# Six buffers of sorted rows over attention's memory, loads in two parts, gating on VectorE, new engine orders in the attention steps

### What does this kernel compute?

```python
h = _layernorm(x) * (1 + ca) + sa
x = x + ga * _L0_attn_ref(h, w_dq, w_uq, w_dkv, w_ukv, w_out)
h = _layernorm(x) * (1 + cb) + sb
x = x + gb * _L0_ffn_ref(h, Wg, W0a, b0a, W0b, b0b, W1a, b1a, W1b, b1b)

def _L0_ffn_ref(x, ...):
    top_expert = jnp.argmax(softmax(x @ Wg.T), axis=-1)
    out0 = gelu(x @ W0a.T + b0a) @ W0b.T + b0b
    out1 = relu(x @ W1a.T + b1a) @ W1b.T + b1b
    return where(top_expert == 0, out0, out1)
```

### Which lines change?

The buffers of attention and of its weights are now allocated so that their memory is given back before the expert stage, and six tile buffers are laid over it in place of two. A tile's rows come in two loads, the part g (256 words of a row) first, the residual, gate and row number after it. VectorE multiplies by the gate, GpSimd only adds the residual. ScalarE copies both parts of the down weights, the second one later. A Gelu on one element stands ahead of the stage. In attention's steps the parts stand in another order on TensorE, ScalarE, VectorE and GpSimd, and some of them work one batch later. The declarations that only change their allocator are left out here.

```diff
@@ -86,14 +86,6 @@
-        xs = sb("xs", [P, XR * TT, D])
...
@@ -108,42 +100,12 @@
-        p_all = sb("p_all", [P, 2 * TJ * ROW])
-        p0 = p_all[:, 0:NH * S].rearrange("p (h s) -> p h s", h=NH)
...
@@ -155,6 +117,49 @@
+        attention = ctx.enter_context(ExitStack())
+
+        def early(name, shape, dt=F32):
+            return attention.enter_context(nc.sbuf_tensor(name, shape, dt))
+
+        XR = 8
+        qs, ks = ([early(f"{side}{i}", [RM, NH, S], BF16) for i in range(3)] for side in ("qs", "ks"))
+        xs = early("xs", [P, XR * TT, D])
...
+        p_all = early("p_all", [P, NH * (S + P)])
...
@@ -178,16 +183,14 @@
         sign = flat[1][0:NB, 4 * D:6 * D].rearrange("p (r d) -> p r d", d=D)
 
 
-
-        with ExitStack() as attention:
-            qs, ks = ([attention.enter_context(nc.sbuf_tensor(f"{side}{i}", [RM, NH, S], BF16)) for i in range(3)]
-                      for side in ("qs", "ks"))
+        attention.close()
+        TILES = 6
         up_w = [sb(f"up_w{i}", [P, KT, FE * P], F32R) for i in range(2)]
         down_w = [sb(f"down_w{i}", [P, FE, D], F32R) for i in range(2)]
         hid_hi, hid_lo = sb("hid_hi", [P, FE, TS], F32R), sb("hid_lo", [P, FE, TS], F32R)
         hid = sb("hid", [P, FE, TS])
         g_hi, g_lo = sb("g_hi", [P, KT, TS], F32R), sb("g_lo", [P, KT, TS], F32R)
-        tile_rows = [p_all[:, i * TJ * ROW:(i + 1) * TJ * ROW].rearrange("p (j w) -> p j w", w=ROW) for i in range(2)]
+        tile_rows = [sb(f"tile_rows{i}", [P, TJ, ROW]) for i in range(TILES)]
 
 
         x_in0, x_in1, weights_in, mod_in, mod_rest_in = (sem(n) for n in
@@ -216,14 +219,14 @@
             "st1 mv1 ve1 rs1 st2 mv2 ve2 rs2".split())
         total_done, total_ready, bits_ready, mask_ready, gap_ready = (sem(n) for n in
             "total_done total_ready bits_ready mask_ready gap_ready".split())
-        tile_in0, tile_in1, tg_done, g_hi_ready, g_lo_ready, up_w_hi, up_w_lo, down_w_hi, down_w_lo = (sem(n) for n in
-            "tile_in0 tile_in1 tg_done g_hi_ready g_lo_ready up_w_hi up_w_lo down_w_hi down_w_lo".split())
+        tg_done, g_hi_ready, g_lo_ready, up_w_hi, up_w_lo, down_w_ready = (sem(n) for n in
+            "tg_done g_hi_ready g_lo_ready up_w_hi up_w_lo down_w_ready".split())
         up_done, gelu_done, hid_ready, hid_hi_ready, hid_lo_ready, down_part, down_done = (sem(n) for n in
             "up_done gelu_done hid_ready hid_hi_ready hid_lo_ready down_part down_done".split())
-        y_ready, y_gated, out_ready, row_of_ready, out_stored = (sem(n) for n in
-            "y_ready y_gated out_ready row_of_ready out_stored".split())
+        y_ready, y_gated, out_ready, row_of_ready = (sem(n) for n in "y_ready y_gated out_ready row_of_ready".split())
+        g_in, rest_in, out_stored = ([sem(f"{n}{i}") for i in range(TILES)] for n in ("g_in", "rest_in", "out_stored"))
         x_in, rows_in, last_in, put = (x_in0, x_in1), (rows_in0, rows_in1), (last_in0, last_in1), (sorted0, sorted1)
-        q_in, k_in, tile_in = (q_in0, q_in1), (k_in0, k_in1), (tile_in0, tile_in1)
+        q_in, k_in = (q_in0, q_in1), (k_in0, k_in1)
 
 
         splits = [(wdkv[0][:], wdkv[1][:], wdkv_raw), (wuk[0][:], wuk[1][:], wuk_raw), (wuv[0][:], wuv[1][:], wuv_raw),
@@ -357,7 +360,6 @@
 
             def step(at):
                 load_maxima(at(3))
-                load_last_gate(at(4))
                 rest_of_weights(at(0))
                 stack_q(at(1), 0)
                 stack_q(at(1), 1)
@@ -367,23 +369,35 @@
                 stack_k(at(1), 2)
                 store_mod_rows(at(1))
                 load_rows(at(3))
+                load_last_gate(at(4))
                 prefetch_x(at(-2))
 
             pipeline(step)
 
-            def load_tile(i):
+            def tile_source(i):
+                return sorted_dram[i * TS:(i + 1) * TS, :].rearrange("(j p) w -> p j w", p=P)
+
+            def load_g(i):
 
                 if i >= NT:
                     return
-                wait(sp, out_stored, 16 * TJ * (i - 1))
-                sp.dma_start(tile_rows[i % 2], sorted_dram[i * TS:(i + 1) * TS, :].rearrange("(j p) w -> p j w", p=P)
-                             ).then_inc(tile_in[i % 2], 16)
+                k = i % TILES
+                wait(sp, out_stored[k], 16 * TJ * (i // TILES))
+                sp.dma_start(tile_rows[k][:, :, 0:D], tile_source(i)[:, :, 0:D]).then_inc(g_in[k], 16)
+
+            def load_rest(i):
+
+                k = i % TILES
+                sp.dma_start(tile_rows[k][:, :, D:ROW], tile_source(i)[:, :, D:ROW]).then_inc(rest_in[k], 16)
 
             for n in range(2):
                 sp.wait_ge(put[n], 16 * NB)
+            load_g(0)
             for i in range(NT):
-                load_tile(i)
-            sp.wait_ge(out_stored, 16 * TJ * NT)
+                load_g(i + 1)
+                load_rest(i)
+            for i in range(NT - TILES, NT):
+                sp.wait_ge(out_stored[i % TILES], 16 * TJ * (i // TILES + 1))
 
         @block.tensor
         def _(pe):
@@ -397,7 +411,7 @@
             READERS = {
                 "T1": ((h32_ready, 1, 1),), "Q": ((q1_ready, 1, 1), (qr_ready, 1, 1)), "CKV": ((ckv_ready, 1, 1),),
                 "K": ((k1_ready, 1, 1), (kr_ready, 1, 1)), "V": ((v_ready, 1, 1),), "MT": ((mt_ready, 1, 1),),
-                "PVa": ((o_ready, 2, 1),), "PVb": ((o_ready, 2, 2),), "OT0": ((attn_ready, 2, 1),), "OT1": ((attn_ready, 2, 2),),
+                "PVa": ((o_ready, 2, 1),), "PVb": ((o_ready, 2, 2),), "OT0": ((attn_ready, 2, 2),), "OT1": ((attn_ready, 2, 1),),
                 "AT": ((a_hi_ready, 1, 1), (a_lo_ready, 1, 1)), "OP": ((gated_ready, 1, 1),), "RANK": ((pos_ready, 1, 1),)}
 
             def bank_left(users):
@@ -629,31 +643,31 @@
             def step(at):
                 s_chunk(at(2), 0)
                 compress(at(1), ("PVa", at(4)), ("CKV", at(2)))
+                turn_maxima(at(3), ("OP", at(5)), ("OT0", at(5)), ("MT", at(4)))
+                turn_values(at(4), 1, ("RANK", at(6)), ("T1", at(1)), ("K", at(2)))
+                project_q(at(1), ("PVb", at(4)), ("V", at(2)))
                 turn_values(at(4), 0, ("MT", at(3)), ("OP", at(5)))
-                turn_values(at(4), 1, ("T1", at(1)), ("RANK", at(6)))
-                project_q(at(1), ("PVb", at(4)), ("V", at(2)))
-                st_chunk(at(3), 0)
                 s_chunk(at(2), 1)
                 expand_k(at(1), ("OT1", at(4)), ("T1", at(1)))
-                st_chunk(at(3), 1)
+                st_chunk(at(3), 0)
                 turn_attn(at(4), ("OT0", at(4)))
                 s_chunk(at(2), 2)
-                st_chunk(at(3), 2)
+                st_chunk(at(3), 1)
                 expand_v(at(1), ("Q", at(1)))
                 s_chunk(at(2), 3)
+                st_chunk(at(3), 2)
+                turn_z1(at(0), ("K", at(1)))
+                project_out(at(4), ("AT", at(4)))
+                s_chunk(at(2), 4)
                 st_chunk(at(3), 3)
                 values(at(3), 0, ("CKV", at(1)), ("PVa", at(4)))
-                project_out(at(4), ("AT", at(4)))
-                s_chunk(at(2), 4)
+                rank(at(5), ("T1", at(0)), ("K", at(1)), ("OT1", at(4)), ("RANK", at(6)))
+                s_chunk(at(2), 5)
                 st_chunk(at(3), 4)
                 values(at(3), 1)
-                rank(at(5), ("K", at(1)), ("OT1", at(4)), ("RANK", at(6)))
-                s_chunk(at(2), 5)
                 st_chunk(at(3), 5)
-                turn_z1(at(0), ("RANK", at(5)), ("K", at(1)))
                 values(at(3), 2, ("V", at(1)), ("PVb", at(4)))
                 values(at(3), 3)
-                turn_maxima(at(2), ("OP", at(4)), ("MT", at(3)))
 
             mt_out = BANK["MT"][0:3 * NH, 0:P].bitcast(BF16)
             pipeline(step)
@@ -667,10 +681,10 @@
 
                 if i >= NT:
                     return
-                pe.wait_ge(tile_in[i % 2], 16 * (i // 2 + 1))
+                pe.wait_ge(g_in[i % TILES], 16 * (i // TILES + 1))
                 for k in range(KT):
                     for j in range(TJ):
-                        mm = pe.transpose(ps_t[:, k * TS + j * P:k * TS + (j + 1) * P], tile_rows[i % 2][:, j, k * P:(k + 1) * P], ident[:])
+                        mm = pe.transpose(ps_t[:, k * TS + j * P:k * TS + (j + 1) * P], tile_rows[i % TILES][:, j, k * P:(k + 1) * P], ident[:])
                 mm.then_inc(tg_done, 1)
 
             def up(i):
@@ -692,8 +706,7 @@
 
             def down(i):
 
-                pe.wait_ge(down_w_hi, i + 1)
-                pe.wait_ge(down_w_lo, i + 1)
+                pe.wait_ge(down_w_ready, 2 * (i + 1))
                 wait(pe, y_ready, 2 * i)
                 for n in range(FE):
                     pe.wait_ge(hid_hi_ready, FE * i + n + 1)
@@ -842,30 +855,31 @@
                 act.activation((p0, p1)[tile][:, h0:h0 + n, :], ps_t[:].rearrange("p (h s) -> p h s", h=n), ACT.Exp, scale=SCALE).then_inc(exp_done, 1)
 
             def step(at):
-                maxima_rows(at(3))
```

(140 more changed lines are left out.)

### Where does the old version spend its time?

The page is one execution under the profiler, slowest core; times in us unless marked ns, Lnnn a source line. Parts: engine busy times, 40 slices in busy tenths (PEclk is TensorE's granted clock), DMA queues, the critical chain, the costliest instruction groups (busy, mean ns, idle before and its releaser), DMA issues.

```text
span 742.7 us, 11514 instructions
## 1 busy us (share of the span) xinstructions
PE 492.8 (66%) x4137; PEld 397.7 (54%) x4137; DVE 450.4 (61%) x883; ACT 284.9 (38%) x415; POOL 247.7 (33%) x257
## 2 busy tenths in 40 slices
PE   4457988988988898889789873056527337165191
PEld 3245766766776676658666542045517337155181
DVE  4474688788779878887877733328145153262450
ACT  2435636453645454455535440035133133131230
POOL 8311224233323433342333113405043152251446
PEclk9867999898999899999989986558678677587686
DMA  9766879668856987698669213440230211202301
GB/s 270 126 93 87 125 105 164 86 140 149 127 116 139 155 104 135 140 153 102 125 117 152 79 47 89 171 170 17 97 113 15 99 46 67 88 22 92 113 15 42
DMA packets 53463, 79.64 MB, mean 107 GB/s; under 512 B 6799, under 2 KB 42256, under 8 KB 53408
## 3 DMA queue, kind: packets, MB, share of 16 engines
q1 hardware_dynamic: 48640, 59.76, 44.9%
q0 software_dynamic: 4768, 19.16, 6.7%
HBM read 34.12 MB, written 19.75 MB: 73 GB/s over the span
## 4 chain that ended last, share of the span: by engine, by line
PE 43%; issue 18%; POOL 13%; DVE 12%; DMA 11%; ACT 1%; SPq 1%; POOLq 0%; DVEq 0%; ACTq 0%
DMA p_all<-sorted_scratch 7%; PE ps_s L443 5%; PE ps_t L465 4%; POOL out L1441 3%; POOL p_all L1434 3%; PE ps_s L425 3%; POOL p_all L1432 3%; DVE mx_parts L1103 3%; DVE mx L1090 3%; PE ps_s L392 2%; PE ps_s L393 2%; PE ps_s L394 2%; PE ps_t L425 2%; DMA out<-p_all,row_of 2%; PE ps_t L673 2%
## 5 line engine op out<-in xcount | busy, mean ns | idle before, releaser
L1090 DVE TENSOR_REDUCE mx<-ps_s 128x4 f32<-128x1024 f32 (+1 forms) x96 | 117.4, 1223 | 52.9 <-PE ps_s L425 52.8
L842 ACT ACTIVATE p_all<-ps_t 128x1024 f32<-128x1024 f32 x96 | 98.4, 1025 | 82.3 <-PE ps_t L425 82.3
L673 PE MATMUL ps_t<-ident,p_all 128*128 128x128 f32 x72 | 16.8, 410 | 117.4 <-DMA p_all<-sorted_scratch 117.4
L673 PEld LDWEIGHTS ps_t<-ident,p_all 128*128 128x128 f32 x72 | 13.5, 214 | 120.5 <-DMA p_all<-sorted_scratch 120.4
L1432 POOL TENSOR_TENSOR p_all<-p_all 128x512 f32<-128x512 f32 x18 | 23.3, 1296 | 147.9 <-DVE p_all L1263 147.9
L1233 DVE TENSOR_TENSOR g_lo<-ps_t,g_hi 128x1024 fp32r<-128x1024 f32 x9 | 11.0, 1225 | 100.6 <-ACT g_hi L893 100.6
L443 PE MATMUL ps_s<-ks,qs 96*128 96x256 bf16 (+1 forms) x512 | 60.2, 251 | 17.8 <-issue 11.3
L465 PE MATMUL ps_t<-qs,ks 99*128 99x256 bf16 (+1 forms) x512 | 60.5, 253 | 5.5 <-ACT p_all L842 3.9
L1353 POOL DMA_INDIRECT sorted_scratch<-comb,pos x32 | 32.5, 1016 | 89.0 <-DVE pos L1017 84.1
L1375 POOL TENSOR_TENSOR parts_q<-rest_q,parts_q 128x512 bf16<-128x512 f32 x16 | 18.6, 1161 | 128.0 <-ACT parts_q L791 128.0
L443 PEld LDWEIGHTS ps_s<-ks,qs 96*128 96x128 bf16 x512 | 37.4, 99 | 31.4 <-issue 12.4
(11 more groups left out here) (210 smaller groups left out, 1390.7 us busy)
## 6 DMA issues: line engine op xcount, KB each, us to landing
p_all<-sorted_scratch SPq DMA_DIRECT2D x9, 1538.0 KB, 6.4
qs<-parts_q SPq DMA_DIRECT2D x96, 128.0 KB
ks<-parts_k SPq DMA_DIRECT2D x96, 128.0 KB
rows<-mod_rows_scratch SPq DMA_DIRECT2D x16, 384.0 KB, 8.1
xs<-x SPq DMA_DIRECT2D x16, 256.0 KB, 7.7
comb<-mod_rows_scratch SPq DMA_DIRECT2D x32, 128.0 KB, 4.0
p_all<-wmod SPq DMA_DIRECT2D x1, 1024.0 KB, 6.6
p_all<-waT SPq DMA_DIRECT2D x1, 1024.0 KB, 9.1
```

The lines of the kernel that those rows point to most:

```text
L673: mm = pe.transpose(ps_t[:, k * TS + j * P:k * TS + (j + 1) * P], tile_rows[i % 2][:, j, k * P:(k + 1) * P], ident[:])
L842: act.activation((p0, p1)[tile][:, h0:h0 + n, :], ps_t[:].rearrange("p (h s) -> p h s", h=n), ACT.Exp, scale=SCALE).then_inc(exp_done, 1)
L1090: dve.tensor_reduce(dst, ps_s[:].rearrange("p (h k) -> p h k", h=n), AX_X, ALU.max).then_inc(max_done, 1)
```

### How fast was the old version?

| | |
|---|---|
| time, median of 3 runs | 747.21 us (746.86 to 748.64) |
| profiled execution, own time | 744.4 us |
| its span in the profile | 742.7 us |
| mean granted TensorE clock | 0.819 of full speed |
| busy: PE / DVE / ACT / POOL | 492.8 / 450.4 / 284.9 / 247.7 us |
| chain that ended last | PE 43%, issue 18%, POOL 13%, DVE 12%, DMA 11% |

### What was expected?

The prediction took the expert stage as bound by load latency through two tile buffers, then by TensorE with six, and counted TensorE's waits in attention: 747 - 109 (tiles) - 3 (ends) - 32 (attention) = 603 us, range 580 to 630.

### Faster or slower?

Faster: a run takes 15.5% less time than it did.

The kernel after the change takes 630.63 us (629.45 to 632.59, 4 runs) against 747.04 us before, a ratio of 0.845 with a 95% interval of 0.841 to 0.848. That is 0.6 us above the upper end of the predicted range, 580 to 630 us, and 28 us above the likeliest case.

A forecast was written before the change was run, and what follows sets the result against it.

The forecast's parts named there:

- the price per tile: Expert stage: with six buffers TensorE's work is left, 13.8 us per tile, 8 tiles 110 us, saving 109 us.
- The ends: At the ends of the expert stage: some 3 us saved from the shorter first load and the lighter tail.
- the attention term: Attention steps: two TensorE waits, 2.2 and 1.5 us, mostly go; 2 us saved per step, 32 us over 16 steps.
- The strongest way to the other side: Attention's moved order starves VectorE and TensorE over 7 us per step, expert stage gains all: about 750 us; slower given 0.02.

### Why the prediction missed its range

**The main cause of the gain was named, and its size came out close.** The prediction said that two buffers make the load of each tile wait for the stores of the tile two ahead, 27.4 us a tile, and that with six only TensorE's work is left, 13.8 us a tile, saving 109 us from the first tile's bias to the last's. Measured were 13.7 us a tile and 110 us. With two buffers again, and all else of the change kept, the kernel took 725.7 us against 630.6, with 25.7 us a tile. So 95 of the 116 us of gain hang on the four more buffers; the rest of the change, attention's new orders among it, is worth 20 us even with two.

**That the price per tile fits so well is in part luck.** The 13.8 us were 13.3 us for TensorE, read from a stretch of before without a load to wait for, and 0.5 us on top because VectorE nearly bound too. TensorE's own work came to 12.5 us a tile, at a granted clock of 1.00 where that stretch had 0.96, and it waited 1.0 us a tile for VectorE. One part was too high, the other too low.

**The move of the gating costs instead of helping.** The prediction counted it as 1.4 us a tile on VectorE. With the multiplication back on GpSimd the kernel took 626.8 us, about 4 us less, and 12.9 us a tile: TensorE's waits for VectorE in the expert stage fell from 9.3 to 3.1 us. On VectorE the move cost 2.1 us of busy time a tile, because an operation beside it grew longer as well.

**The ends were under-sized.** The prediction gave them 3 us. From the last split of the row maxima in attention to the first tile's bias the profile went from 83.2 to 74.1 us, and from the last bias to the end from 15.6 to 12.8 us, 11.9 us together. With attention's old orders that first stretch took 80.2 us, so some 6 us of it belong to the new orders, whose first split also comes 3.7 us later, and 3 us to the rest of the change.

**The step that failed is the attention term: "I take 2 us per step of 3.7, 32 us over 16 steps".** The prediction found two waits on TensorE in each step, 2.2 us for the low part of h (the normed input) and 1.5 us for the split row maxima, and took most of them as time to be had. (They did not come in every step: over 340 us of before they add up to 43.1 us, about 3.2 a step.) Both waits did go. But ten steps in the middle of attention took 250.9 us after and 252.1 before, 0.1 us less for each, and with the old orders put back alone the kernel took 633.9 us, only 3.2 us more. In place of the old waits TensorE waits 31.4 us, in a stretch of 296, for row maxima that VectorE takes late: its first layer norm now stands in front of the third maximum and costs TensorE 2.56 us there, while VectorE stands idle 4.5 us at the end of that step. In the profile's spans the last split was forecast 32 us earlier and came 6.5 us later. These 38.5 us, less the 8.9 us by which the ends were under-sized and 0.3 us that the tiles gained beyond their forecast, are the miss of 29 us in the profiled executions (28 us in the medians).

**VectorE's list was in the loop, before as after.** Each engine works through a fixed list, and one buffer of scores passes between TensorE and VectorE six times per step: TensorE fills it, VectorE reduces it. The two old waits hung on VectorE as well: the low part of h stood on GpSimd behind a wait of 1.58 us for VectorE's second layer norm, and the split maxima behind a cast of 1.80 us on VectorE. Taking these waits away moved the wait to another place of VectorE's list. Moving the first layer norm from in front of the third maximum to the step's end, where VectorE stood idle, gave 617.0 us, 0.7 us per step, and 17.8 us of waiting then stood at the choice of the expert, further along the list. Cutting both layer norms to 32 of 256 columns, 2.6 us of VectorE's busy time per step, gave 598.4 us with the new orders and shortened the step by 1.8 us. With the old orders the same edit took 2.0 us from VectorE, shortened the step by 1.5 us and gave 610.8 us from 633.9. The prediction saw VectorE at 228 of 296 us, said that other waits would grow, and still counted on TensorE's waits alone.

VectorE is not shown to be the whole of the loop: one us taken from its busy time shortens the step by about 0.7 us in either order, and TensorE's busy time fell by 0.6 to 0.9 us per step in these runs too, as the granted clock rose from 0.92 and 0.90 to 0.94. What sets the 22.7 us that remain, the rest of TensorE's list, ScalarE's exponentials or the loads into the stacks, was not tried and stays open.

The strongest way to the other side, an attention order that costs 7 us per step, did not come about.

### What carries over to other kernels?

Where a load waits for a store through too few buffers, count the period as the work of the busiest engine in a stretch without that wait, and then ask how close the next engine comes: here the busiest engine's 12.5 us became 13.7 us through the next one. Where engines pass one buffer back and forth in fixed orders, do not add up the waits of one of them; ask what the other does in that time, and what its next wait would be. Follow a wait back past the engine that it names: here GpSimd stood between TensorE and VectorE. Put work that nobody awaits soon where its own engine stands idle, and look in the trace afterwards at which wait took the place of the old one.

### What did the runs show of the hardware?

Some of VectorE's operations took longer beside one of GpSimd's. In the expert stage the low part of the hidden rows (two SBUF inputs) takes 0.68 us at the median and up to 2.21 us, and its mean is 1.15 us; with the gating on GpSimd the longest was 1.30 us and the mean 0.91 us. The view of that tile, kernel after, then with the gating on GpSimd:

```profile
L1267 DVE TENSOR_TENSOR hid_lo<-hid,hid_hi x36: 675/682/2210, 497.4 to 611.1; 128x512 fp32r<-128x512 f32 x36
```

```profile
L1267 DVE TENSOR_TENSOR hid_lo<-hid,hid_hi x36: 678/684/1297, 501.5 to 609.1; 128x512 fp32r<-128x512 f32 x36
```

More work on GpSimd thus did not mean longer operations on VectorE; it matters which ones meet. A long one of the kernel after, beside GpSimd's addition of the residual:

```profile
568.07 2.19 DVE L1267 TENSOR_TENSOR hid_lo<-hid,hid_hi 128x512 fp32r<-128x512 f32 x1
568.38 1.31 POOL L1458 TENSOR_TENSOR tile_rows<-tile_rows 128x512 f32<-128x512 f32 x1
```

In attention after the change two normalising operations took 1.57 us, from 272.30 us, beside this one of GpSimd, where the same two took 0.74 us in the kernel with the first layer norm moved:

```profile
272.25 1.14 POOL L1401 TENSOR_TENSOR parts_q<-rest_q,parts_q 128x512 bf16<-128x512 f32 x1
```

The cast of 1.80 us on which the split maxima waited before is the same kind of case. It began at 251.42 us, GpSimd's addition of 1.29 us at 251.88, and both ended within 0.1 us of each other. After the change the same cast took 0.18 us at the median:

```profile
251.88 1.29 POOL L1329 TENSOR_TENSOR comb<-z,xs 128x512 f32<-128x512 f32 x1
```

```profile
L1118 DVE CAST mx_parts<-mx_rest x16: 180/182/320, 63.5 to 430.8; 128x32 bf16<-128x32 f32 x16
```

The row maxima, which read PSUM, kept to 1.21 to 1.23 us in all 96 instances. The Trainium skill, "GPSIMD Engine Reference", section "Key points", says that GpSimd shares its SBUF interfaces with VectorE, and that they contend where VectorE's instruction has two SBUF inputs or runs in a mode that uses both ports. The trace agrees for the two-input operation, 2.19 us beside GpSimd's addition against 0.68 us at the median. That the normalising or the cast, each with one tensor input, ran in such a mode is not shown by any run here.
